# Linear attention: decay from spread rows of F, scores per head in row groups, state update on GpSimd

## The edit

F is computed once as rows (head by token), written to DRAM and spread by DMA over all 128 partitions, 1 MB per chunk, into three buffers. GpSimd adds a float32 mask to a chunk's rows in one instruction of 2048 columns. ScalarE takes the exponential per head, with a bias per partition that holds -F_s and the inverse norm of k. The scores are 16 matmuls over 32 rows, one per head, without a spread copy of q. The normalization of k in place is gone; k's square and the state update move to GpSimd, the copy of turned q to VectorE. Zero fills of the next layer's slots are issued four per batch, where all were issued at the start.

```diff
-        later = m.sb("later", [P, HALF], BF16)
-        heads = m.sb("heads", [96, H * P], BF16)
+        later = m.sb("later", [P, P])
...
+        RF = 3
+        Fr = [m.sb(f"Fr{j}", [P, H, P]) for j in range(RF)]
...
         for c in range(C):
             if c + 1 < C:
                 plan += [f"qT{c + 1}", f"kT{c + 1}"]
-            for q in range(G):
-                plan += [f"S{c}{q}", f"G{c}{q}"]
-                if c and q == 1:
-                    plan += [f"t{c - 1}", f"i{c - 1}"]
-                if c and q == 2:
-                    plan += [f"o{c - 1}"]
+            plan += [f"S{c}{j}" for j in range(HG)]
+            if c:
+                plan += [f"t{c - 1}", f"i{c - 1}"]
             if c + 1 < C:
                 plan += [f"U{c}"]
+            if c:
+                plan += [f"o{c - 1}"]
...
 SyncE
+                    sp.dma_start(frow.rearrange("c h t -> h c t"), ftv[:, :].rearrange("h (c t) -> h c t", c=C)).then_inc(s_fw, 16)
+                    sp.wait_ge(s_fw, 16 * (b + 1) + 1)
+                    for c in range(C):
+                        if c >= RF:
+                            sp.wait_ge(e_D.sem, e_D.after(b, (c - RF) * G + G - 1))
...
+                        sp.dma_start(Fr[c % RF][:, :, :].rearrange("p h t -> p (h t)"),
+                                     frow[c:c + 1, :, :].rearrange("c h t -> c (h t)").partition_broadcast(P)).then_inc(s_fl[c % RF], 16)
+                    for _ in range(4):
+                        if k < SLOTS // P // FILL:
+                            fill_slots(sp, slots, g.zero, s_fill, k)
+                            k += 1
...
 TensorE
-                            last = nc.tensor.matmul(bank[:, :], kT[c % 3][:, q, :], Qd[q].rearrange("p h t -> p (h t)"), start=True, stop=True)
...
-                            nc.tensor.matmul(bank[:, :], identb[:, :], later[:, :], start=True, stop=False)
                             for j in range(HG):
-                                h = HG * q + j
-                                nc.tensor.matmul(bank[:, j * P:(j + 1) * P], heads[:, h * P:(h + 1) * P], FP[:, c * P:(c + 1) * P],
-                                                 start=False, stop=False, skip_group_check=True)
-                            last = nc.tensor.matmul(bank[:, :], FN[:, c * P:(c + 1) * P], heads[:, q * HALF:(q + 1) * HALF],
-                                                    start=False, stop=True)
...
+                        for j in range(HG):
+                            pe.wait_ge(*banks.emptied(key, f"S{c}{j}"))
                         for q in range(G):
                             for j in range(HG):
+                                bank, rows = banks.of(key, f"S{c}{j}"), slice(HP * j, HP * (j + 1))
+                                last = nc.tensor.matmul(bank[:, q * P:(q + 1) * P], kT[c % 3][rows, q, :], qT[c % 3][rows, q, :],
+                                                        start=True, stop=True)
...
 ScalarE
-                            a.activation(Dg[q % 2][:, :, :], bank[:, :].rearrange("p (h t) -> p h t", h=HG), ACT.Exp).then_inc(e_D.sem, 1)
+                            for q in range(G):
+                                h = HG * q + j
+                                last = a.activation(Dg[j % 2][:, q, :], Fr[c % RF][:, h, :], ACT.Exp, bias=sF[:, c * H + h:c * H + h + 1])
+                            last.then_inc(e_D.sem, 1)
...
 GpSimd
-                            p_.tensor_tensor(Qd[q], qT[c % 3][:, q, :].unsqueeze(1).broadcast_to([P, HG, P]),
-                                             hmask[:, :].unsqueeze(2).broadcast_to([P, HG, P]), ALU.mult).then_inc(e_Qd.sem, 1)
+                        p_.tensor_tensor(sq[:, c * H:(c + 1) * H, :], k, k, ALU.mult).then_inc(e_sq.sem, 1)
...
+                        p_.tensor_tensor(Fr[c % RF][:, :, :], Fr[c % RF][:, :, :], later[:, :].unsqueeze(1).broadcast_to([P, H, P]),
+                                         ALU.add).then_inc(e_Fm.sem, 1)
...
+                        p_.tensor_tensor(Sd[:, :, :], St[c % 2][:, :, :], dec[:, c * H:(c + 1) * H].unsqueeze(2).broadcast_to([P, H, HD]),
+                                         ALU.mult).then_inc(e_Sd.sem, 1)
...
+                        p_.tensor_tensor(St[(c + 1) % 2][:, :, :], Sd[:, :, :], Um[:, :, :], ALU.add).then_inc(e_st.sem, 1)
...
+                    for c in range(C - 1):
+                        weigh_k(c)
+                        if c + 2 < C:
+                            mask(c + 2)
+                        next_state(c)
...
 VectorE
-                        v.tensor_copy(fp, fv).then_inc(c_.sem, 1)
-                        v.tensor_tensor(r, fv, fp, ALU.subtract).then_inc(c_.sem, 1)
...
-                    v.tensor_tensor(rn[:, :], nt[:, :], ny[:, :], ALU.mult).then_inc(t_.sem, 1)
...
+                        v.tensor_copy(qT[c % 3][:, :, :], banks.of(key, f"qT{c}")[:, :].rearrange("p (g t) -> p g t", g=G)).then_inc(e_qT.sem, 1)
...
+                    v.scalar_tensor_tensor(sF[:, :], nl[:, :], -0.5, nF[:, :], ALU.mult, ALU.add).then_inc(e_sF.sem, 1)
...
-                        v.tensor_tensor(kpad[:, heads_of, 0:HD], kpad[:, heads_of, 0:HD], rn[:, heads_of].unsqueeze(2).broadcast_to([P, H, HD]),
-                                        ALU.mult).then_inc(e_kp.sem, 1)
```

More of the change, by code:

```diff
@@ L1344, in gla_layer @@
         zc, za, ze, zl, zr, f = (small(n) for n in ("zc", "za", "ze", "zl", "zr", "f"))
[L1345 to L1351, removed]
+        n2, nl = (small(n) for n in ("n2", "nl"))
+        Ft, nF, eF, dec, sF, dF, wk = (small(n) for n in ("Ft", "nF", "eF", "dec", "sF", "dF", "wk"))
+        frow = nc.dram_tensor("gla_frow", (C, H, P), F32).ap()
+        RF = 3
+        Fr = [m.sb(f"Fr{j}", [P, H, P]) for j in range(RF)]
+        held = [len(range(j, C, RF)) for j in range(RF)]
         qT = [m.sb(f"qT{j}", [P, G, P]) for j in range(3)]
         kT = [m.sb(f"kT{j}", [P, G, P]) for j in range(3)]
-        Dg = [m.sb(f"Dg{j}", [P, HG, P]) for j in range(2)]
+        Dg = [t[:, :, :].rearrange("p a b -> p (a b)").rearrange("p (h t) -> p h t", h=HG) for t in xn2]
         odd = m.sb("odd", [P, G, HALF])
@@ L1360, in gla_layer @@
         St = [m.sb(f"St{j}", [P, H, HD]) for j in range(2)]
-        Um = m.sb("Um", [P, H, HD])
-        Sd = m.sb("Sd", [P, H, HD])
-        o1 = [m.sb(f"o1{j}", [P, H, HD]) for j in range(2)]
+        o1 = [th[0][:, j * D:(j + 1) * D].rearrange("p (h k) -> p h k", h=H) for j in range(2)]
+        Um, Sd = (th[1][:, j * D:(j + 1) * D].rearrange("p (h k) -> p h k", h=H) for j in range(2))
         bst = m.sb("bst", [P, C, 6])
@@ L1410, in gla_layer, with rows_in @@
             ev("x", 4), ev("U", C - 1))
-        e_Qd, e_oT = ev("Qd", C * G), ev("oT", C)
-        s_w, s_pre, s_dv, s_split, s_tick, s_pre8, s_ln = (m.sem(n) for n in ("s_w", "s_pre", "s_dv", "s_split", "s_tick", "s_chunk", "s_ln"))
-        s_xl, s_mom = m.sem("s_xload"), m.sem("s_mom")
+        e_oT = ev("oT", C)
+        s_w, s_pre, s_dv, s_tick, s_pre8, s_ln = (m.sem(n) for n in ("s_w", "s_pre", "s_dv", "s_tick", "s_chunk", "s_ln"))
+        s_xl, s_mom, s_fw = m.sem("s_xload"), m.sem("s_mom"), m.sem("s_frow")
+        s_fl = [m.sem(f"s_fload{j}") for j in range(RF)]
+        def rows_in(b, c):
+            return s_fl[c % RF], (b * held[c % RF] + c // RF + 1) * 16 + 1
         e_xv, e_xl1, e_xy, e_xs = ev("xv", 1), ev("xl1", 1), ev("xy", 1), ev("xs", 1)
@@ L1434, in _ @@
                     sp.dma_start(out, src).then_inc(s_w, 16)
[L1435 to L1438, removed]
+                k = 0
+                for b in range(B):
+                    if b + 1 < B:
+                        load_x(b + 1)
+                    sp.wait_ge(e_ftv.sem, e_ftv.after(b, 1))
+                    if b:
+                        for c in range(C - RF, C):
+                            sp.wait_ge(*rows_in(b - 1, c))
+                    sp.dma_start(frow.rearrange("c h t -> h c t"), ftv[:, :].rearrange("h (c t) -> h c t", c=C)).then_inc(s_fw, 16)
[3 more added lines that the diff above has]
+                            sp.wait_ge(e_D.sem, e_D.after(b, (c - RF) * G + G - 1))
+                        elif b:
+                            last = max(n for n in range(C) if n % RF == c)
+                            sp.wait_ge(e_D.sem, e_D.after(b - 1, last * G + G - 1))
+                        sp.dma_start(Fr[c % RF][:, :, :].rearrange("p h t -> p (h t)"),
[4 more added lines that the diff above has]
+                            k += 1
             @block.tensor
@@ L1470, in batch @@
                 def batch(b, key):
[L1472 to L1477, removed]
+                    pe.wait_ge(e_f.sem, e_f.after(b, 0))
                     for h in range(2):
@@ L1500, in batch @@
                         last.then_inc(banks.full_sem(key, f"vg{c}"), 1)
+                    pe.wait_ge(*banks.emptied(key, "Fn"))
+                    pe.wait_ge(e_ftv.sem, e_ftv.after(b, 1))
+                    bank = banks.of(key, "Fn")
+                    for c in range(C):
```

(131 more changed lines are left out.)

127 lines of the change are left out of this document (30 added, 97 removed).

## The program it belongs to

```python
q = silu(x @ Wq.T); k = silu(x @ Wk.T); v = silu(x @ Wv.T)      # per head
f = log_sigmoid(x @ Wf.T)                                        # one per token and head
k = k / maximum(norm(k), 1e-12)
# per token t and head:
S = exp(f_t) * S + k_t[:, None] * v_t[None, :]
o = q_t @ S
o = layernorm(o * sigmoid(x @ Wg1.T @ Wg2.T)) * ln_w @ Wo.T
```

## Baseline

| what | before |
|---|---|
| median of 3 runs | 3819.81 us (3818.81 to 3822.42) |
| the profiled execution, its time | 3821.89 us |
| its span | 3820.0 us |
| PE busy | 3244.9 us (85%) |
| DVE busy | 1889.8 us (49%) |
| ACT busy | 1597.6 us (42%) |
| POOL busy | 1429.0 us (37%) |
| window 2030 to 2950 us, inside the linear attention: PE, DVE, ACT, POOL busy | 822.42, 538.02, 343.85, 226.67 us of 920 |
| same window: granted TensorE clock, DMA share | 0.92, 0.01 |

### Profiler output for the unedited kernel

How to read it: one execution, slowest core, us unless ns; L and a number is a source line. 1 busy time by engine, 2 the same in 40 slices (tenths; PEclk the granted TensorE clock), 3 DMA queues, 4 the chain that set the end, 5 groups by cost and what they waited for, 6 DMA issues and landing times. The chain is left out here.

```text
span 3820.0 us, 51077 instructions
## 1 busy us (share of the span) xinstructions
PE 3244.9 (85%) x17244; PEld 2330.8 (61%) x17316; DVE 1889.8 (49%) x3079; ACT 1597.6 (42%) x3013; POOL 1429.0 (37%) x1232
## 2 busy tenths in 40 slices
PE   4888888888665999996889889898898954999998
PEld 2444444444365888885455555565655654888887
DVE  7999999999730110110556556555565621011010
ACT  5888888887442111111334333333343343111111
POOL 4988898888433111111113122131231323111111
PEclk8999999999856999998899899998998955999999
DMA  5652222222234113111920000000000045112210
GB/s 151 173 167 71 72 73 73 67 73 73 85 142 181 67 64 114 65 65 59 228 60 1 2 1 2 1 1 1 2 1 1 1 159 207 65 66 73 104 66 16
DMA packets 151992, 276.24 MB, mean 72 GB/s; under 512 B 15719, under 2 KB 108330, under 8 KB 151712
## 3 DMA queue, kind: packets, MB, share of 16 engines
q1 hardware_dynamic: 132544, 221.90, 18.5%
q0 software_dynamic: 17920, 50.50, 3.7%
q10 hardware_dynamic: 1248, 0.31, 0.0%
HBM read 162.25 MB, written 114.59 MB: 72 GB/s over the span
## 5 line engine op out<-in xcount | busy, mean ns | idle before, releaser
L659 POOL TENSOR_TENSOR ssm_hh<-ssm_hh,ssm_crep 128x1024 f32<-128x1024 f32 x256 | 605.0, 2366 | 123.9 <-DVE ssm_hh L820 119.1
L820 DVE TENSOR_TENSOR_SCAN ssm_hh<-ssm_Ad,ssm_slot 128x1024 f32<-128x1024 f32 x256 | 584.3, 2283 | 20.6 <-DVE ssm_slot L814 0.5
L397 PE MATMUL ssm_yps<-ssm_hh,ssm_diag 128*128 128x512 f32 x1024 | 503.4, 596 | 12.5 <-POOL ssm_hh L659 12.4
L1770 POOL TENSOR_TENSOR gla_th<-gla_qT,gla_hmask 128x512 f32<-128x512 f32 x128 | 137.9, 1093 | 756.7 <-DVE gla_kpad L1929 636.0
L387 PEld LDWEIGHTS ssm_slot<-g_ident,ssm_vT 128*128 128x128 f32 x2048 | 231.3, 142 | 292.2 <-DVE ssm_hh L820 142.5
L533 ACT ACTIVATE ssm_vT<-ssm_xn,ssm_BT 128x256 f32<-128x256 f32 x960 | 407.7, 496 | 0.0
L387 PE MATMUL ssm_slot<-g_ident,ssm_vT 128*128 128x128 f32 x2048 | 298.5, 280 | 91.0 <-DVE ssm_hh L820 59.0
L523 ACT ACTIVATE ssm_Ad<-ssm_delta,ssm_negA 128x1024 f32<-128x1024 f32 x256 | 293.8, 1148 | 136.6 <-DVE ssm_hh L820 128.3
L814 DVE SCALAR_TENSOR_TENSOR ssm_slot<-ssm_Ad,ssm_slot 128x1024 f32<-128x1024 f32 x256 | 309.7, 1210 | 25.5 <-PE ssm_slot L387 21.1
L1171 ACT ACTIVATE f1e_h<-f1e_psH 128x512 f32<-128x512 f32 x160 | 95.5, 597 | 494.2 <-PE f1e_psH L1139 494.2
L1171 ACT ACTIVATE f2e_h<-f2e_psH 128x512 f32<-128x512 f32 x160 | 95.5, 597 | 493.3 <-PE f2e_psH L1139 493.3
(11 more groups left out here) (347 smaller groups left out, 5528.2 us busy)
## 6 DMA issues: line engine op xcount, KB each, us to landing
ssm_crep<-ssm_crows SPq DMA_DIRECT2D x128, 512.0 KB, 3.7
slots<-g_zero SPq DMA_DIRECT2D x54, 771.0 KB, 10.1
f1e_rows<-slots SPq DMA_DIRECT2D x40, 514.0 KB, 10.3
f2e_rows<-slots SPq DMA_DIRECT2D x40, 514.0 KB, 10.1
f1w<-in_W SPq DMA_DIRECT2D x16, 1024.0 KB, 7.8
f2w<-in_W SPq DMA_DIRECT2D x16, 1024.0 KB, 7.8
g_xres<-in_x SPq DMA_DIRECT2D x8, 1024.0 KB, 11.7
xmid<-g_xres SPq DMA_DIRECT2D x8, 1024.0 KB, 4.5
```

Source lines behind the costliest of these rows:

```text
L397: last = nc.tensor.matmul(yps[:, c, h * HALF:(h + 1) * HALF], diag[:, k, :], hh[t % RING][:, h * HALF:(h + 1) * HALF], start=(n == 0), sto ...
L659: p_.tensor_tensor(hh[t % RING][:, :], hh[t % RING][:, :], crep[N % 3][:, :], ALU.mult).then_inc(s_hc, 1)
L820: v.tensor_tensor_scan(hh[t % RING][:, :], Ad[t % 3][:, :], slot[t % 2][:, :], 0.0, ALU.mult, ALU.add).then_inc(s_h, 1)
```

## Measured

Run time went down by 1.5%.

| kernel | median, us | ratio to before, 95% interval |
|---|---|---|
| before | 3820.95 (3818.81 to 3822.42) | |
| after | 3761.45 (3760.34 to 3763.83) | 0.9846 (0.9828 to 0.9863) |

The kernel is faster by 59.5 us, a third of the 171 us forecast (3820.95 - 3650).

A forecast was written before the change was run, and what follows sets the result against it. TensorE's order was taken to bind before, an 8.0 us loop after. Savings of 147 us in 64 chunks and 32 us ahead of them took 3820 to about 3641, taken as 3650 us; range 3560 to 3750.

The forecast's parts named there:

- TensorE binds before: In the linear attention TensorE's order sets the chunk of 10.33 us; scores and decay exponents take 6.1 us of it.
- Scores in row groups at 2.2 us per chunk: Sixteen small score matmuls over 32 rows, row groups overlapping half as well as column groups: about 2.2 us per chunk.
- the way to slower by row groups in series (4.6 us): Row groups run one after another: scores 4.6 us, loop 10.4 us, kernel about 3855 us; slower was given 0.13.
- The loop behind TensorE takes 8.0 us: Per chunk, score banks refilled only after the last masked product of the chunk before: 8.0 us, saving 2.3 us per chunk.
- What binds next: Per chunk after the change: TensorE 6.4 us, GpSimd about 6, ScalarE 5.7, all below the 8.0 us loop.
- Some 4 us per batch saved ahead of the chunks: Dropping row splitting and norm refinement ahead of the chunks saves some 4 us in each of 8 batches, 32 us.
- VectorE held by the mask in the chunks: In the slower case the long mask holds VectorE another 0.5 us, part of chunks losing 0.6 us x 64 = 38 us.

## Looking back

### Why the direction was right and the size wrong

The main cause of the gain is TensorE's relief. Before, TensorE was busy for 77.68 of the 80.37 us of a batch's chunks, and work taken from it came off the chunk nearly in full: with the mask and the -F_s matmuls left out of the kernel before, and nothing else changed, it took 3723.07 us against 3819.51. The change took the decay matmuls off TensorE and made the scores of a chunk in 1.17 us; a quiet chunk went from 10.33 to 8.79 us, the chunks of a batch from 80.37 to 69.19 us. The rest of that batch lost 3.9 us, so that 7.28 remained; the mean of seven batches is 6.8 us, and the kernel gained 59.5.

Point by point:

- *TensorE binds before.* Right, as above.
- *Scores in row groups at 2.2 us per chunk.* On the safe side: sixteen matmuls over 32 rows take 1.17 us at a granted clock of 1.00, much as the sixteen over column groups do (1.08 us in the same trace), and 1.65 in the mean of all chunks, so the way to slower by row groups in series (4.6 us) did not come. The Trainium skill, "TensorEngine Tiling (Array Packing)", Key Properties, says that different tiles can load weights and multiply in parallel; the trace agrees.
- *The loop behind TensorE takes 8.0 us.* This step failed, in its path: a quiet chunk takes 8.79 us and the median one 9.17, so that the chunks of a batch gained 11.18 us where 18.4 were forecast. The forecast closed the loop through the score banks; it counted two groups of exponentials (2.2 us), and ScalarE's copy of turned k had no place in it. In the trace the loop takes in all of ScalarE's work for a chunk: that copy waits 2.44 us for VectorE's output product of an earlier chunk, and behind it come the copy, four groups of exponentials (two times 2.45 us) and a second copy before the next wait. With four wide exponentials in place of the sixteen the chunks of a batch fell from 69.1 to 64.0 us, 5 of the 7.2 us that were missing: ScalarE's exponentials are in the loop. With the copy freed from its wait alone the kernel took 3735.04 us (28 us less), but the chunks of a batch fell only to 67.9 us, so the wait by itself is the smaller part; with the copy moved behind one group of exponentials the kernel took 3732.21 us.
- *What binds next.* The forecast put TensorE's 6.4 us behind the loop, then GpSimd's 6 and ScalarE's 5.7, and had no sum for VectorE. With four wide exponentials in place of sixteen the kernel took 3712.32 us in one run, and a quiet chunk 7.85 us, of which VectorE waited only 0.76 us for the exponentials ahead of its first masked product. That its row of instructions binds there is read from the trace and was not tried.
- *Some 4 us per batch saved ahead of the chunks.* This step failed by sign. The splitting of rows ahead of the projections was gone, but from a batch's last sum with x to the next batch's last tanh only 0.85 us were gained (0.21 in the mean of seven batches): TensorE was busy for 28.10 of 29.64 us there before and for 27.75 of 28.79 after, and the last tanh waits 1.33 us for its projections in both traces. Behind it 1.70 us were lost, since GpSimd's first two masks held two small VectorE instructions to 2.82 and 3.24 us, where they take 0.23 and 0.29 us without. With the masks put between GpSimd's squares the kernel took 3706.95 us, 54 us less than after, the most that any single edit gave back. The stretch up to the first exponential then took 7.99 us, 3.8 less than the 11.82 before the change: a saving of about the forecast's size was there, and the hold, which the forecast put at nothing here, ate it.
- *The end of a batch.* The forecast had no term for it, so it was put at nothing; it grew by 3.05 us. The last product with v takes 1.94 us in one piece there, where its last quarter had 0.43 us left before, and the state's product 1.97 us against 1.10 us. One part is the order (all of the product waits for the last masked product), the other TensorE's clock: behind chunks in which TensorE was busy for 51.34 of 68.82 us the granted clock at the end of a batch was 0.66, and 0.50 (1.2 GHz) in these two products; behind chunks with 77.68 of 80.37 us it was 0.79, and 1.00 (2.4 GHz) in them. At 1.00 the whole product with v takes 1.08 us, so I estimate 1.08 - 0.43 = 0.65 us for the order and (1.94 - 1.08) + (1.97 - 1.10) = 1.73 us for the clock; the other 0.67 us stay open.

Per batch the forecast had 8 x 2.3 + 4 = 22.4 us and 7.28 came. The missing 15.1 us are, in this batch, 18.4 - 11.18 = 7.2 in the chunks, 4 + 0.85 = 4.85 ahead of them (+1.70 - 0.85 measured), and 3.05 at the end.

The forecast had VectorE held by the mask in the chunks, and only as a way to slower. The hold was real, but in the kernel after it struck ahead of the first chunk, where the two masks run back to back.

### What to carry to other kernels

When the engine that binds is relieved, list for each instruction of the next engine every wait it has, also those that only guard a buffer: here a wait on an output product, where the end of a masked product would do, was worth 28 us. Add up all of that engine's work between two such waits, not only the part that the forecast's loop passes through: here that was four groups of exponentials and two copies in place of two groups. A long GpSimd instruction is priced not by its own length but by the small VectorE instructions on the path that fall into it; here VectorE's products that read PSUM kept their time beside the masks, and moving two masks per batch off the SBUF-only instructions gave back 54 us. And look at the granted clock in stretches that nobody meant to touch: at the end of a batch it went from 0.79 to 0.66 after TensorE's share of the chunks had fallen from 97% to 75%.

### What the runs showed of the hardware

- GpSimd's float32 mask of 128x2048 (4.53 us) held three kinds of VectorE instructions that read and write only SBUF until its end: a clamp of 128x128 took 2.82 us in place of 0.23, a sum of two such operands 3.24 in place of 0.29, an output product of 128x256 1.56 and 1.78 in place of 0.43. Not all such instructions were held: a reduction with one SBUF operand (128x1024 to 128x64) took 1.22 us beside the mask and without it. VectorE's products of PSUM and SBUF (L1963, 0.69 us) ran on beside the mask. The Trainium skill, "SBUF — State Buffer", section "SBUF: two separate sides", calls the shared pair of ports an exclusive lock that is held for the whole instruction; the trace agrees, down to the moments at which the held instructions end.
- Eight ScalarE exponentials of 128 columns with a bias follow each other at 2.45 / 8 = 0.31 us, though the mean of one is 388 ns: they overlap. Wide ones of 512 columns had a mean of 623 ns.
- The 1 MB of rows spread by DMA to all partitions per chunk raised the DMA share in the chunks from 0.01 to 0.51 and cost little: GpSimd's masks waited 14.5 us for it over 48 chunks, and ScalarE's exponentials never for the masks.
